# Reordering VectorE's work around the row minimum, and moving one copy from ScalarE to VectorE, in a masked attention and expert layer

**Profile.** One profiled execution on the slowest core, in us unless ns is written; L12 is line 12 of the kernel. 1 busy time (PEld: TensorE's weight loads), 2 busy tenths in 40 slices (PEclk: granted clock), 3 DMA queues, 4 the chain that ended last, 5 costly groups with the idle time before them and its releaser, 6 DMA issues. The chain is left out here.

```text
span 831.1 us, 24525 instructions
## 1 busy us (share of the span) xinstructions
PE 784.5 (94%) x8886; PEld 688.8 (83%) x8886; DVE 671.8 (81%) x1488; ACT 657.0 (79%) x1047; POOL 305.9 (37%) x674
## 2 busy tenths in 40 slices
PE   5799999999999999999999999995899999999992
PEld 4568888888888888888888888874899999999992
DVE  6888888888888888888888888885888788888870
ACT  5489999899889988988998899993466676778750
POOL 6311224244254252342442533323404343354343
PEclk9899999999999999999999999998999999999997
DMA  9931202022021020220220201016635575758621
GB/s 290 257 95 28 46 2 59 21 40 59 2 59 41 20 60 22 39 59 13 49 51 9 59 28 34 27 27 224 215 116 143 154 225 150 231 151 247 193 27 22
DMA packets 54645, 74.76 MB, mean 90 GB/s; under 512 B 4732, under 2 KB 47356, under 8 KB 54524
## 3 DMA queue, kind: packets, MB, share of 16 engines
q1 hardware_dynamic: 45372, 56.34, 21.6%
q0 software_dynamic: 9152, 16.85, 12.1%
HBM read 65.68 MB, written 16.37 MB: 99 GB/s over the span
## 5 line engine op out<-in xcount | busy, mean ns | idle before, releaser
L908 PE MATMUL ps<-ident,scores 128*128 128x128 f32 x2048 | 275.6, 278 | 2.9 <-DVE probsT L821 1.4
L908 PEld LDWEIGHTS ps<-ident,scores 128*128 128x128 f32 x2048 | 227.0, 141 | 53.6 <-ACT probsT L499 20.4
L499 ACT COPY probsT<-ps 128x512 f32<-128x512 f32 x384 | 212.4, 588 | 59.5 <-PE ps L908 59.5
L473 ACT ACTIVATE scores<-scores,row_min 128x2048 f32<-128x2048 f32 x127 | 256.2, 2017 | 1.6 <-DVE row_min L706 1.6
L706 DVE CUSTOM_DVE_ANT_0 scores<-ps,mask,row_min 128x1024 f32<-128x1024 f32 x128 | 164.3, 1284 | 31.2 <-DVE row_min L684 20.8
L684 DVE CUSTOM_DVE_ANT_0 scores<-ps,mask 128x1024 f32<-128x1024 f32 x128 | 156.5, 1223 | 35.9 <-PE ps L891 32.9
L891 PE MATMUL ps<-keysT,queriesT 96*128 96x512 f32 x512 | 156.1, 422 | 5.6 <-issue 2.4
L927 PE MATMUL ps<-probsT,values 128*32 128x128 f32 x4096 | 137.9, 276 | 0.8 <-DVE outT L828 0.8
L927 PEld LDWEIGHTS ps<-probsT,values 128*32 128x32 f32 x4096 | 104.2, 109 | 21.8 <-issue 21.8
L1347 POOL DMA_INDIRECT out<-y_sb,ids x43 | 76.2, 1772 | 117.2 <-ACT y_sb L1407 104.4
L891 PEld LDWEIGHTS ps<-keysT,queriesT 96*128 96x128 f32 x512 | 86.1, 191 | 23.6 <-DVE row_min L706 8.6
(11 more groups left out here) (227 smaller groups left out, 1070.3 us busy)
## 6 DMA issues: line engine op xcount, KB each, us to landing
w_raw<-in_L_ffn_W SPq DMA_DIRECT2D x32, 1024.0 KB, 7.1
mask<-in_adj POOLq DMA_DIRECT2D x16, 512.0 KB, 6.3
slots_x<-probsT SPq DMA_DIRECT2D x16, 260.0 KB, 7.8
x_in_sb<-slots_x SPq DMA_DIRECT2D x16, 260.0 KB, 2.9
scores<-in_L_gnn_x SPq DMA_DIRECT2D x4, 512.0 KB, 7.7
x_q<-in_x SPq DMA_DIRECT2D x16, 128.0 KB, 2.2
probsT<-in_x SPq DMA_DIRECT2D x1, 2048.0 KB, 14.6
values<-in_L_gnn_v SPq DMA_DIRECT2D x1, 2048.0 KB, 18.5
```

What stands on the lines that cost most here:

```text
L473: nc.scalar.activation(buf, buf, ACT.Exp, bias=row_min[:, 1, g % 4:g % 4 + 1], scale=-1.0, accum_out=row_sum[:, bass.ds(t * H + g, 1)]).th ...
L499: nc.scalar.copy(probsT[:, g, BPG * grp:BPG * grp + BPG, :], t_ps[grp % 2][:, :].rearrange("p (c n) -> p c n", n=P)).then_inc(act_ev, 1)
L908: last = nc.tensor.transpose(t_ps[grp % 2][:, i * P:i * P + P], scores[:, h % SM, m:m + P], ident[:, :])
```

**Starting point.**

| quantity | value |
|---|---|
| time, median of 3 runs | 833.5 us (832.8 to 835.46) |
| the profiled execution | 832.86 us, span 831.1 us |
| TensorE busy over the span | 784.5 us, 94% |
| VectorE / ScalarE / GpSimd busy | 671.8 / 657.0 / 305.9 us |
| stretch 300 to 400 us: TensorE, VectorE, ScalarE, GpSimd | 100.00, 86.17, 89.80, 40.60 us |
| stretch 620 to 700 us (experts): the same | 80.00, 65.45, 56.16, 32.15 us |
| the output step's multiplication (L694), each | 424 ns, 15 times in the tiles' loop, 94.5 to 556.3 us |
| ScalarE's copy of half the queries, each | 592 ns |
| half a mask (L539), each | 418 ns |

**Task.**

```python
q = layernorm(x).reshape(n, 8, 32) * 32 ** -0.5         # k from x2, vv from v, in the same way
scores = einsum('hnd,hmd->hnm', q, k)
scores = where(adj > 0, scores, -9e15)
x = x + einsum('hnm,hmd->hnd', softmax(scores), vv)      # heads joined again
y = layernorm(x)
w, idx = top_k(y @ Wg + bg, 2); w = softmax(w)
out = x + sum over the two experts e of w * (gelu(y @ W1[e] + b1[e]) @ W2[e] + b2[e])
```

**Patch.** In VectorE's loop over the heads, the output step (reciprocal, multiplication, copy of the ranks) stands behind the second half of the row minimum and the copy of group 2 in the eighth head, instead of between the two halves. The second half of the next tile's mask is made in the fifth head instead of the seventh. The second half of the queries is copied by VectorE at the end of the second head, instead of by ScalarE at that head's beginning. In the expert stage GpSimd has three drains, behind blocks 2, 8 and 14.

```diff
--- before.py
+++ after.py
@@ -457,8 +457,6 @@
 
         def tile(phase, it, odd):
             for h in range(H):
-                if phase in (FIRST, MID, LAST) and h == 1:
-                    copy_queries(it, 1)
                 if h == 3 and to_route(it) is not None:
                     copy_rows(to_route(it))
                 two = back(phase, it, h, 2)
@@ -667,6 +665,12 @@
             if (h, half) in ((6, 1), (7, 0), (7, 1)):
                 find_weights(r, 2 * (h - 6) + half - 1)
 
+        def copy_queries(t):
+            dve.wait_ge(q_tr, 2 * t + 2)
+            wait(dve, s_done, 2 * H * t)
+            nc.vector.tensor_copy(out=queriesT[:, BATCH:H, :], in_=a_ps[0:KS, :].rearrange("p (h n) -> p h n", n=P)
+                                  ).then_inc(q_ev, 1)
+
         def copy_ranks(r):
             dve.wait_ge(ranked, r + 1)
             wait(dve, slots_found, r)
@@ -684,18 +688,6 @@
                     nc.vector.tensor_tensor_reduce(
                         out=scores[:, h % SM, 0:HALF], in0=s_ps[0][:, :], in1=masks[odd][:, 0:HALF], scale=1.0, scalar=3e38,
                         op0=ALU.add, op1=ALU.min, accum_out=row_min[:, 0, h % 4:h % 4 + 1]).then_inc(first_min, 1)
-                if phase != FIRST and h == 7:
-                    dve.wait_ge(exp_done, H * it)
-                    wait(dve, att_ready, it - 1)
-                    nc.vector.reciprocal(r_den[:, :], row_sum[:, bass.ds((it - 1) * H, H)]).then_inc(den_ready, 1)
-                    dve.wait_ge(den_ready, it)
-                    dve.wait_ge(o_tr, it)
-                    wait(dve, x1_ready, it - 1)
-                    nc.vector.tensor_tensor(att[:, :].rearrange("p (h d) -> p h d", d=DH),
-                                            a_ps[:, 0:D].rearrange("p (h d) -> p h d", d=DH),
-                                            r_den[:, :].unsqueeze(2).to_broadcast([P, H, DH]), ALU.mult).then_inc(att_ready, 1)
-                    if to_route(it) is not None:
-                        copy_ranks(to_route(it))
                 route_step_at(it, h, 0)
                 if phase != DRAIN:
                     dve.wait_ge(s_done, 2 * u + 2)
@@ -722,9 +714,23 @@
                     if phase == FIRST and g == H - 1 or phase == MID and isinstance(it, int) and it == 1 and g == H - 1:
                         dve.wait_ge(padded, 16 * 2 * E)
                     copy_group(t, g, 2)
+                if phase != DRAIN and h == 1:
+                    copy_queries(it)
+                if phase != FIRST and h == 7:
+                    dve.wait_ge(exp_done, H * it)
+                    wait(dve, att_ready, it - 1)
+                    nc.vector.reciprocal(r_den[:, :], row_sum[:, bass.ds((it - 1) * H, H)]).then_inc(den_ready, 1)
+                    dve.wait_ge(den_ready, it)
+                    dve.wait_ge(o_tr, it)
+                    wait(dve, x1_ready, it - 1)
+                    nc.vector.tensor_tensor(att[:, :].rearrange("p (h d) -> p h d", d=DH),
+                                            a_ps[:, 0:D].rearrange("p (h d) -> p h d", d=DH),
+                                            r_den[:, :].unsqueeze(2).to_broadcast([P, H, DH]), ALU.mult).then_inc(att_ready, 1)
+                    if to_route(it) is not None:
+                        copy_ranks(to_route(it))
                 route_step_at(it, h, 1)
-                if phase in (FIRST, MID) and h in (3, 6):
-                    mask_half(it + 1, h // 6, 1 - odd)
+                if phase in (FIRST, MID) and h in (3, 4):
+                    mask_half(it + 1, h - 3, 1 - odd)
                 if phase != FIRST and h in (1, 5):
                     b = 2 * it - 2 + h // BATCH
                     dve.wait_ge(pv_done, b + 1)
@@ -1355,6 +1361,8 @@
             if s >= 2:
                 scatter_block(s - 2)
             read_meta(s, s % 2, loads_to(s))
+            if s in (2, 8, 14):
+                nc.gpsimd.drain()
         scatter_block(E - 2)
         scatter_block(E - 1)
```

**After the run.**

| | before | after |
|---|---|---|
| time, median | 833.18 us (832.8 to 835.46) | 824.41 us (823.07 to 826.14) |
| span of the profiled execution | 831.1 us | 822.6 us |
| start of the last row minimum of attention | 556.93 us | 551.44 us |
| start of the last scatter of attention | 584.81 us | 580.92 us |
| start of the first scatter of the experts | 621.51 us | 618.86 us |

A forecast was written before the change was run, and what follows sets the result against it. TensorE was taken to set the pace in the attention tiles. The sum was 833.5 - 6.5 (output step) + 2 (queries' copy), with 0 for the drains, giving 829.0 us, range 825.5 to 833.5 us.

The forecast's parts named there:

- 15 x 0.43 = 6.5 us: Eighth head: TensorE's 0.43 us wait for the row minimum should go, over the 15 loop turns that have the output step.
- The mask taken out of the seventh head: 0.42 us of mask work leaving VectorE's seventh head, claimed to help the eighth head's minimum end about a microsecond sooner.
- 2 us set aside for the queries' copy: VectorE's queries copy delays the minimum and group 2 copy of heads three and four: estimated loss 0.13 us a tile.
- The strongest case for the other side: VectorE's late copy delays transposes of heads three and four by 0.69 us: 4 us slower, 837.5 us; slower given 0.13.

**Why the prediction was right in direction and short in size.**

**The main cause was put down as nothing.** The prediction gave the three GpSimd drains 0 us, because they fall where GpSimd is idle. That is true of where they were put, and left out what they take away. The kernel before ended with a drain of 5.875 us on GpSimd, behind the last scatter and with all other engines done. With three drains ahead of it the closing one took 0.549 us. The drains alone, with the attention tiles as they were, brought the kernel from 833.2 to 827.88 us, which is 5.3 us (4.1 to 8.3 us by the interval) of the 8.8 us that the whole change gave. The failing step was to count what an added instruction costs and not to ask what ends the program: the profile's sections on busy time and on the chain of waits stop at the last scatter, at 822.58 us of a span of 831.1 us, and the 8.5 us behind it had no term in the sum.

**What a drain does here.** Its length goes with what lies between it and the drain before: with a single early drain behind the third block of experts the closing one took 3.33 us, between the 5.88 us with none and the 0.55 us with three. The four drains of the changed kernel together take 9.7 us, more than the 5.9 us of the one before, but the early three hold up nothing: the longest lasted from 626.9 to 631.7 us, and the next scatter started only at 634.25 us, when its data came from ScalarE; the other two, of 2.10 and 2.22 us, ended 4.4 and 4.5 us ahead of the next scatter. The Trainium skill, in "VectorE: DVE Perf Modes", section "The DRAIN you can't avoid", calls the drains of a program's beginning and end boilerplate of about 12 ns, constant on all five engines. The trace of the kernel before comes near it on three engines (7, 8 and 17 ns), has 80 ns on ScalarE, and differs on GpSimd (5875 ns); the measurement decides.

**The output step was the right mechanism; its price held in the tiles and not to the end.** The prediction read from the waits that TensorE's weight load for the scores waited 0.43 us once a tile for the row minimum of the eighth head, and gave 15 x 0.43 = 6.5 us for putting the output step (the division by the row sum and the copy of the ranks) behind it. The wait is gone, the tile went from 32.99 to 32.62 us, and the last row minimum starts 5.5 us earlier. With the output step moved alone, masks and queries as before, the tile took 32.63 us: it is the whole of the gain in the tiles. The mask taken out of the seventh head, which the prediction counted in, added nothing. With 2 us set aside for the queries' copy the prediction had 4.5 us for all of the change but its drains; without the drains the change gave 2.2 us (2.0 to 4.2 us by the interval). So the forecast counted too much gain in the tiles and none at the end of the program. The two errors partly cancel, and that it missed by no more than 4.6 us (829.0 against 824.41 us) is in part luck.

**The copy of the queries neither gained nor lost.** The prediction saw that TensorE goes from the scores straight to the transposes, and that ScalarE waits there, so that ScalarE's copy was not on the path; that held, since with the copy left on ScalarE the tile took 32.61 us. The 2 us that it set aside for VectorE's later row minima did not come in the steady tiles. VectorE's copy took 0.68 us, but VectorE caught up within one head, since before the change it stood idle ahead of the fourth head, waiting for TensorE's scores. The first half of the fourth head's minimum, before and after:

```profile
406.37 1.23 DVE L684 CUSTOM_DVE_ANT_0 scores<-ps,mask 128x1024 f32<-128x1024 f32 x1 [0.48 <-PE ps L891]
```

```profile
403.04 1.23 DVE L688 CUSTOM_DVE_ANT_0 scores<-ps,mask 128x1024 f32<-128x1024 f32 x1
```

That is 5.08 us behind the second head's copy of group 2 before (401.29 us) and 5.09 us after (397.95 us). The strongest case for the other side, 0.69 us lost in each tile, did not occur.

**What the tiles gained was partly given back.** The last row minimum starts 5.5 us earlier, the last scatter of attention 3.9 us. In the loop's last turn there is no next tile to hide a later output step behind. GpSimd's sum of attention and input waits for the output step and the ranks, and behind this sum stands a scatter of an earlier tile's rows: it started 4.7 us behind the last row minimum before (561.59 us) and 7.4 us after (558.81 us). GpSimd's next rows wait for VectorE and for that scatter to land. The wait ahead of them was 3.6 us before, when VectorE's work ended it, and 4.5 us after, when the scatter's landing ended it:

```profile
567.87 0.19 POOL L399 CAST y_row<-row_id 128x2 int32<-128x2 f32 x1 [3.61 <-DVE picks L793]
```

```profile
565.99 0.19 POOL L399 CAST y_row<-row_id 128x2 int32<-128x2 f32 x1 [4.50 <-DMA slots_x<-y_row,slot_of]
```

Behind the last row minimum these rows come 3.6 us later than before; a later wait for VectorE, which fell from 3.15 to 1.27 us, hides about half of it. With the step in its old place in the last turn alone, the stretch from the last row minimum to the last scatter of attention fell from 29.4 to 28.1 us, and it was 27.9 us before the change.

Another 1.2 us seem lost up to the first scatter of the experts (37.9 us after, 36.7 us before), but that is not the change's doing: with the change and without its drains the same stretch took 36.6 us, and with the drains alone, whose program is that of the kernel before up to there, 38.5 us. The granted clock was lower in the long ones. The stretch in the kernel before, then with the drains alone, then in the change without drains (start to end, length, busy times of TensorE, its weight loads, VectorE, ScalarE and GpSimd with the number of instructions in brackets, mean granted clock, DMA share and GB/s):

```profile
584.80:621.50 36.70, 33.81 (x279) 33.26 (x277) 29.63 (x63) 20.23 (x38) 8.17 (x17) 1.00 0.58 188
```

```profile
584.30:622.80 38.50, 36.32 (x283) 35.85 (x282) 29.73 (x63) 20.23 (x38) 8.18 (x18) 0.94 0.54 179
```

```profile
581.25:617.85 36.60, 35.10 (x283) 34.55 (x282) 29.66 (x63) 20.23 (x38) 8.18 (x18) 0.97 0.57 188
```

At a mean of 1.00 TensorE has its full 2.4 GHz; 0.94 means that the lower level, 1.2 GHz, held in a part of the stretch. With the drains alone this was up to 586 us (0.54 from 584 us on), the end of a low stretch that began at about 575 us, where TensorE was busy for 0.44 us in each 2 us, and again from 592 to 596 us (0.67 and 0.50 in the two halves), behind 2 us in which it was busy for 0.88 us. In the kernel before the first low stretch was nearly over by 584 us (0.96 from 584 to 586 us), and the second did not come, though TensorE was busy for 0.88 us in 2 us there too. Why it fell in the one and not in the other stays open. Executions of one kernel differ by more than this: the ten of the change without its drains lie between 829.11 and 832.3 us. What it gives in the end is known only to 2.0 to 4.2 us (830.98 against 833.2 us by the medians), though the tile's period is known to 0.02 us.

**What stays open.** The drains took 4.83, 3.33, 2.10, 2.22 and 0.55 us behind 51, 40, 18, 16 and 6 software DMAs (DMAs that GpSimd issues; the counts are since the drain before). Whether it is these that are paid for, GpSimd's other instructions or the time gone by was not separated.

**What to carry to other kernels.**

Before pricing a change, subtract the end of the last counted instruction from the span: here 8.5 us lay behind it, and the rows of the line that ends the programs showed a 5.9 us drain on GpSimd. Where such a drain stands at the end, a few drains at places where GpSimd is idle can take it off: three of them brought it to 0.55 us here. In a pipeline bound by one engine, move work off a wait that this engine shows (0.43 us a tile here, of which 0.37 us came), and expect the last turn, which has nothing behind it, to give part back.

**What the runs showed of the hardware.**

A drain on GpSimd is not free: 5.88 us behind 91 software DMAs (16 masks, 32 scatters of attention, 43 of the experts), 3.33 us behind 40, 0.55 us behind 6, although the program had waited for these DMAs to land. The drains of the other engines took 7 to 80 ns in the kernel before.
